# Moving the context copies from ScalarE to VectorE, and the first context of a phase out of the pair before it

## The chip, the cores and the metric

The kernel runs on one core of a Trainium2 chip. Its time is the device time of one execution, in microseconds (us). The chip's engines each have a queue of instructions of their own: TensorE (PE in the profile, PEld its weight loads), VectorE (DVE), ScalarE (ACT), GpSimd (POOL) and SyncE (SP), which here issues all DMAs.

## The reference, cut to what matters

Four attention layers work on `x` (32 x 56 x 160) and a shared context (32 x 1500 x 96). Each has a short part (a small attention, over 48 context tokens or over `x` itself) and, in three of them, a cross attention over all 1500 context rows with 20, 8 and 20 heads:

```
q = x @ wq ; k = ctx @ wk ; v = ctx @ wv
sim = einsum(q, k) * scale        # 32 x heads x 56 x 1500
out = softmax(sim) @ v @ wo + x
```

Two layers end in a gated feed-forward. The result is `x` after the last layer.

## The kernel before

The kernel folds `wq wk'` and `wv wo` into products per head (`w_m`, `w_n`), so that scores are queries (96 wide) times the context, and outputs are probabilities times the context. It needs three forms of a batch element's context: `ctx_raw`, as loaded (125 partitions, 12 chunks of 96 columns); `ctx_hi` and `ctx_lo`, `ctx_raw` rounded to fp32r and the remainder, for the outputs; `ctxT_hi` and `ctxT_lo`, the same of its transpose, for the scores.

Work is staged in three phases (`ph` 0, 1, 2, with 20, 8 and 20 heads), and in each in 16 pairs of batch elements (`b` = 0, 1). Every engine runs the same schedule, written by the helper `schedule(eng, side, main)`:

- `main(t, b)` is the cross attention of one batch element: 12 chunks times 3 (phase 1: 1) groups of heads. A block is three score matmuls (L1143 to L1145), two exponentials on ScalarE (L1841, L1843), the subtraction `p_lo = p - p_hi` on GpSimd (L1614) and three output matmuls (L1158 to L1160), which run three blocks behind. Each block has two slots: 72 slots a batch element in phases 0 and 2, 24 in phase 1.
- `side` holds the other steps: `pre` (the short part, a chain of dependent steps over all engines), `context` (transposes L1068, copies to `ctxT_hi` L1783, subtraction `ctxT_lo` L1442), `queries` (L1045, L1762, L1420), `maxima`, `post` and `normalise`.
- `weave` puts the steps of a `lane` between the slots of `main` by a position that comes from a table of costs (`PARTS`). A part's positions are the same on all engines; an engine that has nothing to do in it (`Idle.nothing`) passes over it. VectorE has no `main`, so it takes its steps in the order of their positions.

`maxima(t, b)` finds a bound of the scores of each query. TensorE makes score pieces of 125 x 500 (L1086), 27 a batch element (phase 1: 12), in three PSUM banks (phase 1: two); VectorE reduces each to its maximum (`mpiece`, L1458 or L1455), which sets the bank free; one more reduction makes `mneg` (L1463), TensorE transposes it (L1091), and VectorE writes it into rows of `q_hi` (L1468). The scores of that batch element wait for this. In the same part ScalarE copies `ctx_raw` to `ctx_hi` in three pieces of 125 x 384 (L1798), placed by `HI_AT` behind pieces 2, 6 and 10 (1, 3, 5 in phase 1), and GpSimd makes `ctx_lo` from each in two subtractions (L1593). When these and the transposes are done, SyncE loads the next `ctx_raw`.

In a pair, the steps of b = 1 are woven into `main(t, 0)` and those of the next pair's b = 0 into `main(t, 1)`. In the last pair of phases 0 and 1 the next phase's first `pre` and `context` take that place (`ahead`). Then come `normalise` and `post` of the last pair, the prologue of the next phase (48 heads' products over all phases, L721 to L742), and `begin`: the first `queries` and `maxima`, with no `main` beside them.

Of the kernel before, what the change touches and what calls it, by code (L numbers as in the profile page):

```python
# [21 lines left out]
ACT = mybir.ActivationFunctionType  # L22
# [113 lines left out]
def xattn_stack(nc, a, sel, hmask, hmask32, out):  # L136

    es = ExitStack()
    with es:
# [244 lines left out]
        def got(name, t, k):  # L384

            return sg[name](t, k)
# [7 lines left out]
        def per(name, t):  # L394

            return sg[name].counts[t.ph]
# [25 lines left out]
        def schedule(eng, side, main):  # L422
# [99 lines left out]
            def pair(t, first=False, last=False):  # L522
                norm = [] if first else [apart(side.normalise(t + (-1), 1))]
                parts = before(t)
                end = [] if first else [part("post", side.post, t + (-1))]
                end += [part("hand", side.hand, t)]
                if not last:
                    pre_a, pre_b = cut(*part("pre", side.pre, t + 1), CUT[t.ph])
                    end += [pre_a]
                if t.ph == 1:  # L530

                    end = end if first else end[1:] + end[:1]
                    weave(main(t, 0, first=first), lane(parts, 0.0, TAIL - 1), lane(end, 0.0, 1), *norm)
                else:
                    weave(main(t, 0, first=first), lane(parts + end), *norm)
                lanes = []
                if not last and t.ph == 1:

                    lanes = [lane(before(t + 1, ()), 2.0, TAIL), lane([pre_b], 0.0, TAIL)]
                elif not last:  # L540
                    lanes = [lane(before(t + 1, pre_b), 0.0, TAIL)]
                elif t.ph < 2:
                    u = At(t.ph + 1, 0, ahead=True)
                    lanes = [lane([part("pre", side.pre, u), part("context", side.context, u, 0)],
                                  3.0 if t.ph else POST[0] + 6.0)]
                weave(main(t, 1, last=last), *lanes, apart(side.normalise(t, 0)))

            for ph in range(3):
# [1 line left out]
                side.prologue(ph)  # L550
                t = At(ph, 0)
                if ph:
                    begin = [part("queries", side.queries, t),
                             part("maxima", side.maxima, t, 0)]
                else:
                    begin = before(t, part("pre", side.pre, t, first=True))
# [621 lines left out]
        def _(dve):  # L1178
            V = nc.vector

            class side(Idle):
# [264 lines left out]
                def maxima(t, b):  # L1446
                    tiles, wide = MAX_TILES[t.ph]
                    for k in range(tiles):
                        for r in range(NPIECE):
                            n = NPIECE * k + r  # L1450
                            yield 2 + n
                            dve.wait_ge(*got("mp_psum", t, NPIECE * tiles * b + n + 1))
                            if t.ph == 1 and r == NPIECE - 1:

# [166 lines left out]
        def _(act):  # L1621
# [3 lines left out]
            class side(Idle):  # L1625
# [158 lines left out]
                            .then_inc(*sig("cth_ready"))  # L1784

                @staticmethod
                def maxima(t, b):

                    for j, n in enumerate(HI_AT[t.ph]):
                        yield 1.5 + n  # L1790
                        if j == 0:
                            act.wait_ge(*got("cr_loaded", t, 16 * (b + 1)))
                            if b == 0 and t.it:

                                act.wait_ge(*got("pv_done", t, -(per("pv_done", t) // 2)))
                            elif b:
                                act.wait_ge(*got("pv_done", t, 0))
                        A(ctx_hi[:, b, 4 * j:4 * j + 4, 0:DC],  # L1798
                          ctx_raw[:, 4 * DC * j:4 * DC * (j + 1)].rearrange("p (c d) -> p c d", c=4), ACT.Copy)\
                            .then_inc(*sig("ctx_hi"))  # L1800

                @staticmethod
                def post(t, last=False):
                    if t.ph == 1:
                        return
# [86 lines left out]
```

## Time and profile before

| | before |
|---|---|
| median of 3 runs | 5798.43 us (5794.77 to 5804.56) |
| profiled execution, its own time | 5794.77 us |
| its span, first to last instruction | 5793.0 us |
| mean granted TensorE clock | 0.973 |
| busy: TensorE, its weight loads | 95%, 79% |
| busy: VectorE, ScalarE, GpSimd | 47%, 55%, 53% |

Busy is the share of the span in which an engine works on an instruction; it is a mean over stages of different kinds. Durations and waits are of the profiled execution. `L1458` is line 1458 of the kernel. Waits are idle time of an engine just before an instruction, put down to what released it.

### The profile page before, as it was taken

How to read it: one execution, taken by the hardware profiler on the slowest of the kernel's cores; microseconds unless marked ns; L12 is line 12 of the kernel's file. 1: busy time of each engine (PE TensorE's matmuls, PEld its weight loads, DVE VectorE, ACT ScalarE, POOL GpSimd, SP SyncE). 2: the span in 40 equal slices, each digit the busy share in tenths (PEclk: the TensorE clock that was granted, in tenths of full speed). 3: DMA queues.
4: the chain of work that ended last, by engine and by line, in shares of the span. 5: the costliest groups of instructions: out<-in, count | busy, mean ns of one | idle time of the engine just before them, and what ended most of it. 6: DMA issues, size and time to landing. Idle time of an engine off the chain costs nothing.

```text
span 5793.0 us, 92358 instructions
## 1 busy us (share of the span) xinstructions
PE 5497.8 (95%) x34224; PEld 4549.4 (79%) x34224; DVE 2717.1 (47%) x4883; ACT 3213.8 (55%) x7568; POOL 3077.4 (53%) x3472
## 2 busy tenths in 40 slices
PE   6999999999999999998999999899999999999998
PEld 5778878878888778786777777688888888888887
DVE  2444444444444444443555555354444555445452
ACT  1455555555555555554555556266666666666665
POOL 0355554554444555553555556166666666666665
PEclk9899999999999999997999999699999999999998
DMA  2000000000000000000111111100000000000000
GB/s 58 13 18 14 17 17 17 17 17 13 15 13 18 18 17 17 14 22 17 28 34 28 32 30 32 28 21 17 18 21 17 22 21 21 17 18 21 17 21 12
DMA packets 85965, 119.98 MB, mean 21 GB/s; under 512 B 42814, under 2 KB 65194, under 8 KB 85514
## 3 DMA queue, kind: packets, MB, share of 16 engines
q1 hardware_dynamic: 85514, 114.07, 6.9%
q8 instruction: 271, 4.44, 0.3%
q14 instruction: 180, 1.47, 0.1%
HBM read 109.56 MB, written 4.46 MB: 20 GB/s over the span
## 4 chain that ended last, share of the span: by engine, by line
PE 69%; DVE 16%; ACT 8%; DMA 3%; POOL 2%; issue 2%; SPq 0%; ACTq 0%; POOLq 0%; DVEq 0%
PE ps_c L703 14%; PE ps_c L1086 6%; PE ps_s L1143 6%; DVE mpiece L1458 6%; PE ps_s L1145 5%; PE ps_s L1144 5%; PE ps_u L1158 5%; PE ps_u L1159 5%; PE ps_u L1160 5%; PE ps_c L1104 3%; DVE uT L1485 2%; ACT p_hi L1843 2%; POOL p_lo L1614 2%; ACT p L1841 2%; PE ps_c L909 1%
## 5 line engine op out<-in xcount | busy, mean ns | idle before, releaser
L1614 POOL TENSOR_TENSOR p_lo<-p,p_hi 125x448 fp32r<-125x448 f32 (+2 forms) x2688 | 2701.5, 1014 | 2256.2 <-ACT p_hi L1843 1619.3
L1841 ACT ACTIVATE p<-ps_s 125x448 f32<-125x448 f32 (+2 forms) x2688 | 1325.0, 493 | 1715.5 <-PE ps_s L1145 1517.1
L1843 ACT ACTIVATE p_hi<-ps_s 125x448 fp32r<-125x448 f32 (+2 forms) x2688 | 1321.2, 492 | 0.0
L1458 DVE TENSOR_REDUCE mpiece<-ps_c 125x1 f32<-125x500 f32 (+1 forms) x1984 | 1231.4, 670 | 116.5 <-PE ps_c L1086 107.9
L1143 PE MATMUL ps_s<-q_hi,ctxT_hi 105*125 105x448 f32 (+3 forms) x2688 | 1001.7, 373 | 36.7 <-ACT p_hi L1843 29.4
L1158 PE MATMUL ps_u<-p_hi,ctx_hi 125*97 125x448 f32 (+2 forms) x2688 | 957.1, 356 | 2.4 <-POOL p_lo L1614 2.3
L1144 PE MATMUL ps_s<-q_lo,ctxT_hi 96*125 96x448 f32 (+2 forms) x2688 | 921.0, 343 | 0.0
L1145 PE MATMUL ps_s<-q_hi,ctxT_lo 96*125 96x448 f32 (+2 forms) x2688 | 918.9, 342 | 0.0
L1159 PE MATMUL ps_u<-p_hi,ctx_lo 125*96 125x448 f32 (+2 forms) x2688 | 910.9, 339 | 0.0
L1160 PE MATMUL ps_u<-p_lo,ctx_hi 125*97 125x448 f32 (+2 forms) x2688 | 910.3, 339 | 0.0
L1086 PE MATMUL ps_c<-ctxT_hi,q_hi 96*125 96x500 f32 (+1 forms) x2112 | 828.3, 421 | 68.8 <-DVE mpiece L1458 53.7
L1143 PEld LDWEIGHTS ps_s<-q_hi,ctxT_hi 105*125 105x125 f32 (+2 forms) x2688 | 504.2, 188 | 181.0 <-ACT p_hi L1843 69.4
L1086 PEld LDWEIGHTS ps_c<-ctxT_hi,q_hi 96*125 96x125 f32 (+1 forms) x2112 | 393.6, 187 | 237.7 <-DVE mpiece L1458 145.2
L1144 PEld LDWEIGHTS ps_s<-q_lo,ctxT_hi 96*125 96x125 f32 (+1 forms) x2688 | 509.8, 190 | 46.8
L1145 PEld LDWEIGHTS ps_s<-q_hi,ctxT_lo 96*125 96x125 f32 (+1 forms) x2688 | 510.3, 190 | 35.5
L1159 PEld LDWEIGHTS ps_u<-p_hi,ctx_lo 125*96 125x96 f32 (+1 forms) x2688 | 442.6, 165 | 93.5
L1160 PEld LDWEIGHTS ps_u<-p_lo,ctx_hi 125*97 125x97 f32 (+1 forms) x2688 | 438.6, 163 | 82.2
L1158 PEld LDWEIGHTS ps_u<-p_hi,ctx_hi 125*97 125x97 f32 (+1 forms) x2688 | 441.3, 164 | 45.0 <-issue 7.0
L1593 POOL TENSOR_TENSOR ctx_lo<-ctx_raw,ctx_hi 125x192 fp32r<-125x192 f32 x576 | 329.1, 583 | 130.9 <-ACT ctx_hi L1798 130.9
L703 PE MATMUL ps_c<-hT,w_m 80*96 80x112 f32 x3072 | 331.5, 268 | 7.2 <-ACT hT L1644 5.9
L703 PEld LDWEIGHTS ps_c<-hT,w_m 80*96 80x96 f32 x3072 | 321.4, 170 | 17.6 <-issue 10.6
L1420 DVE TENSOR_TENSOR q_lo<-ps_c,q_hi 96x224 fp32r<-96x224 f32 x192 | 74.3, 387 | 493.9 <-ACT q_hi L1762 493.9
(228 smaller groups left out, 5845.8 us busy)
## 6 DMA issues: line engine op xcount, KB each, us to landing
ctx_raw<-in_ctx SPq DMA_DIRECT2D x96, 562.5 KB
pT<-recs SPq DMA_DIRECT2D x32, 490.0 KB, 3.6
w_area<-recs SPq DMA_DIRECT2D x32, 490.0 KB, 3.6
w_area<-recs SPq DMA_DIRECT2D x32, 196.0 KB, 3.7
cs<-in_ctx SPq DMA_DIRECT2D x192, 6.0 KB, 2.9
x_between<-x_out SPq DMA_DIRECT2D x32, 80.0 KB
x_in<-x_between SPq DMA_DIRECT2D x32, 80.0 KB
w_area<-in_L_xattn_wq SPq DMA_DIRECT2D x2, 800.0 KB, 5.9
```

The source lines that it names most:

```text
L703: z = mm(dst, lhsT(i), rhs(i), start=(first and i == 0), stop=(last and i == 1))
L1086: mm(C(0, wide, n % banks(t), 0, PIECE), q_hi[0:DC, b, wide * k:wide * k + wide], ctxT_hi[0:DC, b, PIECE * r:PIECE * r + PIECE], start=Tru ...
L1143: mm(dst, ctxT_hi[0:rows_, b, k], q_hi[0:rows_, b, q], start=True, stop=False)
L1144: mm(dst, ctxT_hi[0:DC, b, k], q_lo[:, b, q], start=False, stop=False)
L1145: mm(dst, ctxT_lo[:, b, k], q_hi[0:DC, b, q], start=False, stop=True).then_inc(*sig("sc_psum"))
L1158: mm(dst, ctx_hi[0:kp, cb, c, :], p_hi[0:kp, k % RING, 0:w], start=(c == 0), stop=False)
L1159: mm(ps_u[0:DC, g, 0:w], ctx_lo[0:kp, cb, c, :], p_hi[0:kp, k % RING, 0:w], start=False, stop=False)
L1160: mm(dst, ctx_hi[0:kp, cb, c, :], p_lo[0:kp, k % 3, 0:w], start=False, stop=(c == NC - 1)).then_inc(*sig("pv_done"))
L1458: z = V.tensor_reduce(mpiece[0:wide, k, r:r + 1], C(0, wide, n % banks(t), 0, PIECE), AX.X, ALU.max)
L1614: P.tensor_tensor(p_lo[0:kp, k % 3, 0:w], p32[0:kp, k % 2, 0:w], p_hi[0:kp, k % RING, 0:w].bitcast(F32), ALU.subtract).then_inc(*sig("pl_r ...
L1841: A(p32[0:kp, k % 2, 0:w], ps_s[0:kp, k % 2, 0:w], ACT.Exp, scale=DH[t.ph] ** -0.5)
L1843: A(p_hi[0:kp, k % RING, 0:w], ps_s[0:kp, k % 2, 0:w], ACT.Exp, scale=DH[t.ph] ** -0.5)\
```

## The change

It has two parts. The three copies `ctx_hi<-ctx_raw` of each batch element are taken from ScalarE's `maxima` and put into VectorE's, ahead of the reduction with the number that `HI_AT` names; two of the waits that ScalarE had before them are dropped. And in the last pair of phases 0 and 1 only `pre` of the next phase is left, while its `context` is put at the head of `begin`, behind the prologue; `pre` starts at slot 26 in phase 0 as before, and at slot 16 + 4 = 20 in place of 3 in phase 1.

```diff
                 elif t.ph < 2:
-                    u = At(t.ph + 1, 0, ahead=True)
-                    lanes = [lane([part("pre", side.pre, u), part("context", side.context, u, 0)],
-                                  3.0 if t.ph else POST[0] + 6.0)]
+                    lanes = [lane([part("pre", side.pre, At(t.ph + 1, 0, ahead=True))], POST[t.ph] + (4.0 if t.ph else 6.0))]
                 weave(main(t, 1, last=last), *lanes, apart(side.normalise(t, 0)))
...
                 if ph:
-                    begin = [part("queries", side.queries, t),
+                    begin = [part("context", side.context, t, 0), part("queries", side.queries, t),
                              part("maxima", side.maxima, t, 0)]
...
                             yield 2 + n
+                            if n in HI_AT[t.ph]:
+                                j = HI_AT[t.ph].index(n)
+                                if j == 0:
+                                    dve.wait_ge(*got("cr_loaded", t, 16 * (b + 1)))
+                                    if t.ph == 1 and b == 0 and t.it:
+                                        dve.wait_ge(*got("pv_done", t, -(per("pv_done", t) // 2)))
+                                V.tensor_copy(ctx_hi[:, b, 4 * j:4 * j + 4, 0:DC],
+                                              ctx_raw[:, 4 * DC * j:4 * DC * (j + 1)].rearrange("p (c d) -> p c d", c=4))\
+                                    .then_inc(*sig("ctx_hi"))
                             dve.wait_ge(*got("mp_psum", t, NPIECE * tiles * b + n + 1))
...
-                @staticmethod
-                def maxima(t, b):
-                    for j, n in enumerate(HI_AT[t.ph]):
-                        yield 1.5 + n
-                        if j == 0:
-                            act.wait_ge(*got("cr_loaded", t, 16 * (b + 1)))
-                            if b == 0 and t.it:
-                                act.wait_ge(*got("pv_done", t, -(per("pv_done", t) // 2)))
-                            elif b:
-                                act.wait_ge(*got("pv_done", t, 0))
-                        A(ctx_hi[:, b, 4 * j:4 * j + 4, 0:DC],
-                          ctx_raw[:, 4 * DC * j:4 * DC * (j + 1)].rearrange("p (c d) -> p c d", c=4), ACT.Copy)\
-                            .then_inc(*sig("ctx_hi"))
```

## Rows read from the trace of the kernel before

**Rows 1.** The page: busy time of the engines; the chain that ended last, by line.

```profile
PE 5497.8 (95%) x34224; PEld 4549.4 (79%) x34224; DVE 2717.1 (47%) x4883; ACT 3213.8 (55%) x7568; POOL 3077.4 (53%) x3472
PE ps_c L703 14%; PE ps_c L1086 6%; PE ps_s L1143 6%; DVE mpiece L1458 6%; PE ps_s L1145 5%; PE ps_s L1144 5%; PE ps_u L1158 5%; PE ps_u L1159 5%; PE ps_u L1160 5%; PE ps_c L1104 3%; DVE uT L1485 2%; ACT p_hi L1843 2%; POOL p_lo L1614 2%; ACT p L1841 2%; PE ps_c L909 1%
```

**Rows 2.** Groups by line: busy us, mean ns | idle before, releasers.

```profile
L1614 POOL TENSOR_TENSOR p_lo<-p,p_hi 125x448 fp32r<-125x448 f32 (+2 forms) x2688 | 2701.5, 1014 | 2256.2 <-ACT p_hi L1843 1619.3 <-PE ps_u L1160 614.6
...
L1458 DVE TENSOR_REDUCE mpiece<-ps_c 125x1 f32<-125x500 f32 (+1 forms) x1984 | 1231.4, 670 | 116.5 <-PE ps_c L1086 107.9
...
L1143 PE MATMUL ps_s<-q_hi,ctxT_hi 105*125 105x448 f32 (+3 forms) x2688 | 1001.7, 373 | 36.7 <-ACT p_hi L1843 29.4 <-DVE q_hi L1468 3.6 <-DMA w_ff<-in_L_xattn_ff_w 0.8
...
L1798 ACT ACTIVATE ctx_hi<-ctx_raw 125x384 fp32r<-125x384 f32 x288 | 152.2, 531 | 0.0
```

**Rows 3.** Windows over six maxima stretches; columns: length, busy of PE, PEld, DVE, ACT, POOL.

```profile
781.23:798.31 17.08, 17.04 (x89) 13.93 (x87) 16.40 (x27) 9.80 (x25) 13.70 (x17) 1.00 0.14 42
808.69:826.25 17.56, 16.48 (x81) 12.57 (x79) 17.53 (x32) 9.46 (x23) 13.15 (x16) 1.00 0.20 64
2945.14:2955.04 9.90, 9.34 (x46) 6.53 (x45) 9.34 (x17) 5.79 (x15) 8.72 (x11) 1.00 0.21 38
2970.49:2983.07 12.58, 10.88 (x54) 7.68 (x53) 11.02 (x17) 6.51 (x15) 8.55 (x11) 1.00 0.23 58
4364.94:4382.80 17.86, 17.86 (x97) 15.41 (x96) 16.79 (x27) 10.66 (x26) 14.79 (x18) 1.00 0.11 38
4394.35:4414.68 20.33, 20.06 (x103) 16.59 (x104) 18.90 (x32) 12.29 (x31) 17.23 (x21) 1.00 0.17 55
```

**Rows 4.** Waits of the weight loads: us in total, times, longest.

```profile
PEld ps_c L1086 <- DVE mpiece L1458: 145.2, 291, 3.2
PEld ps_s L1143 <- ACT p_hi L1843: 69.4, 148, 2.0
```

**Rows 5.** Two copies of VectorE, from SBUF and from PSUM: duration ns min/median/max.

```profile
L1205 DVE COPY x_mid<-x_in x48: 225/244/1185, 62.2 to 5577.2; 128x160 f32<-128x160 f32 x48
...
L1311 DVE COPY oz<-ps_c x16: 324/325/325, 80.5 to 2444.7; 128x160 f32<-128x160 f32 x16
```

**Rows 6.** Groups of VectorE by shape: busy us, mean ns | idle before.

```profile
L1239 DVE TENSOR_REDUCE ssum<-sm 128x20 f32<-128x1120 f32 x32 | 42.2, 1319 | 39.1 <-ACT sm L1651 39.1
...
L1239 DVE TENSOR_REDUCE ssum<-sm 128x24 f32<-128x384 f32 x16 | 8.8, 553 | 9.9 <-ACT sm L1651 9.9
...
L1485 DVE TENSOR_TENSOR uT<-uT,w_area 97x448 f32<-97x448 f32 x96 | 94.3, 984 | 58.1 <-DMA w_area<-recs 57.8
...
L1235 DVE TENSOR_TENSOR sm<-ps_u,smx 128x448 f32<-128x448 f32 x15 | 9.4, 624 | 0.5
```

**Rows 7.** Timeline of one copy beside GpSimd: start us, us, instruction.

```profile
2839.79 3.61 POOL L1614 TENSOR_TENSOR p_lo<-p,p_hi 124x448 fp32r<-124x448 f32 x3 [1.09 <-ACT p_hi L1843]
...
2841.09 1.19 DVE L1205 COPY x_mid<-x_in 128x160 f32<-128x160 f32 x1 [2.18 <-DMA x_in<-x_between]
```

**Rows 8.** GpSimd's `ctx_lo` (L1593): all its waits, us and times.

```profile
  ACT ctx_hi L1798: 130.9, 3
```

**Rows 9.** Timeline at the end of phase 1 (VectorE and TensorE).

```profile
3634.58 0.24 DVE L1205 COPY x_mid<-x_in 128x160 f32<-128x160 f32 x1 [4.48 <-POOL vb_s L1580]
...
3667.89 0.60 PE L1068 MATMUL ps_c<-ident,ctx_raw 125*96 125x125 f32 x4 [0.36 <-ACT hT L1644]
...
3670.20 1.26 DVE L1442 TENSOR_TENSOR ctxT_lo<-ps_c,ctxT_hi 96x500 fp32r<-96x500 f32 x2 [0.38 <-ACT ctxT_hi L1783]
...
3670.43 0.36 PE L1158 MATMUL ps_u<-p_hi,ctx_hi 124*97 124x448 f32 x1
...
3671.04 0.36 PE L1158 MATMUL ps_u<-p_hi,ctx_hi 124*97 124x448 f32 x1
```

**Rows 10.** Windows: last main of phase 1; prologue. Ahead of DMA: granted clock.

```profile
3629.00:3673.70 44.70, 36.78 (x211) 28.12 (x210) 16.14 (x28) 19.89 (x40) 18.42 (x20) 0.89 0.18 46
3675.40:3774.40 99.00, 85.86 (x350) 60.89 (x351) 33.90 (x61) 19.63 (x65) 7.15 (x10) 0.50 0.04 10
```

## The prediction

> **What bounds the kernel now.** I read the page's totals and its chain first [rows 1], then the instructions grouped by line [rows 2], then windows over the stretches in which the moved copies run [rows 3], and the list of waits of TensorE's weight loads [rows 4].
>
> TensorE is busy 95% of the span, so over the whole kernel it is the bound, and VectorE at 47% looks like an engine with room. That average is the trap of this case. The chain that ended last passes through the `mpiece` reductions for 6% of the span [rows 1], some 350 us, which an idle engine would not show. The windows say where: [rows 3] are the "maxima stretches" (first reduction of a batch element to the one that makes `mneg`) of b = 0 and b = 1 of one pair in each phase. In them VectorE is busy 16.40 of 17.08, 17.53 of 17.56, 9.34 of 9.90, 11.02 of 12.58, 16.79 of 17.86 and 18.90 of 20.33 us. Its idle time is thus 0.68, 0.03, 0.56, 1.56, 1.07 and 1.43 us. TensorE can only be three score pieces ahead of it (two in phase 1, L1084), and its weight loads already wait 145.2 us in 291 places for a reduction [rows 4]. There are 16 pairs a phase, so each of the six windows stands for 16 stretches.
>
> ScalarE, which does the copies now, is busy 54.5 of the six windows' 95.3 us, and its share of TensorE's waits is small: weight loads wait 69.4 us for `p_hi` [rows 4], of which the matmuls themselves feel 29.4 us [rows 2].
>
> **Part 1: 288 copies `ctx_hi<-ctx_raw` go from ScalarE to VectorE.** Three for each of 96 batch elements, before the reductions 2, 6, 10 (1, 3, 5 in phase 1), which lie inside the stretches.
>
> *Price of one, free.* ScalarE takes 152.2 us for the 288, 0.53 us each [rows 2]. VectorE's is not in the trace. An SBUF copy of 128x160 has a median of 244 ns, the same shape from PSUM 325 ns [rows 5]. Reductions give one column per 1.04 ns ((1319 - 553) / (1120 - 384) [rows 6]); the copy's 81 ns less over 160 columns is half of 160 x 1.04, so SBUF to SBUF it moves two columns in the time of one. For 384 columns that is 244 + 224 x 0.52 = 0.36 us. If the new copy (its output is fp32r) doesn't do that, it is like the 384-column reduction, 0.56 us.
>
> *Price of one, blocked.* The same 128x160 copy also took up to 1185 ns [rows 5]. That one is in [rows 7]: it started at 2841.09 inside GpSimd's `p_lo` subtractions, and ended, 0.94 us late, between two of them. I read it as a copy that has to wait until GpSimd's instruction is over. A `uT` multiplication with both inputs in SBUF shows it too: 984 ns against 624 ns for as many columns with one input in PSUM, 0.36 us more on the mean [rows 6]. In the stretches GpSimd is busy 76.1 of 95.3 us, 80% [rows 3]. A wait of half of 0.94 us in 80% of cases is 0.38 us, less where little of the instruction is left; I take 0.29 us, so 0.65 us a copy. Bounds: 0.36 us, and 0.36 + 0.94 = 1.30 us.
>
> The Trainium skill, page SBUF — State Buffer, section Who interferes with whom, has this as a rule: a VectorE copy that uses two ports takes the pair that it shares with GpSimd for a whole instruction, and whoever comes second is blocked entirely, not slowed. By that rule every copy that finds GpSimd at work waits; by the opposite reading (the 1185 ns an accident) the sum below would be its lower end. The trace agrees with the rule in the rows just named.
>
> *What it costs.* Three copies add D = 1.95 us to a stretch. What VectorE's idle time takes up is free; the rest delays the reductions that follow, these hold the PSUM banks, and TensorE waits with all its score and output matmuls queued behind the next piece (L1085), or at the latest for `mneg` (L1090). D less the idle time: 1.27 + 1.92 + 1.39 + 0.39 + 0.88 + 0.52 = 6.37 us a set of six, times 16 is **102 us**. At 0.36 us a copy (D = 1.08) the same sum is 1.98 x 16 = 32 us, at 0.56 us (D = 1.68) 4.7 x 16 = 75 us, at 1.30 us (D = 3.9) 18.1 x 16 = 289 us. I choose the value between by the `uT` row, which is contended in the same stretches. This time isn't given back later, since TensorE bounds what lies between the stretches.
>
> *What it gives.* ScalarE gets 152 us back, almost all of it where it has 43% idle. The floor is 0, the ceiling the 29.4 us that matmuls wait for `p_hi`; most of these waits can't be due to copies that sit in the stretches, so I take **-4 us**.
>
> *Order of the queue.* GpSimd's `ctx_lo` comes behind the copies and waits for them; its 130.9 us of waiting for them are 3 waits in all, so there is none in the steady state [rows 8]. A copy that ends up to 1 us later than now can make it wait, with `p_lo` behind it. I cost that at nothing, because GpSimd has 20% idle in the stretches; without that cover it is a rival. The waits dropped for b = 1 cost nothing: TensorE executes in order, so a piece that is there implies the earlier outputs.
>
> **Part 2: the first context of phases 1 and 2 comes after the prologue.** Now it is woven into the last pair: in phase 2's case from 3667.89 to 3671.46 (3.6 us [rows 9]), of which TensorE spends some 1.6 us. After the change no main matmul covers it, and `queries` waits for its last `ctxT_lo`. It costs 3.6 us and returns 1.6 us, twice: 4 us, up to 10 us if the clock is low there; I take **+5 us**.
>
> **Part 3: `pre` of phase 2 starts at slot 20 of 24 instead of 3.** Its chain of dependent steps runs from the `x_mid` copy at 3634.58 to 3667.89, 33.3 us, with the main blocks woven into it [rows 9]. TensorE was busy 36.78 of that main's 44.70 us [rows 10]. Now ten of twelve blocks run ahead of the chain: three matmuls take 0.61 us (3670.43 to 3671.04 [rows 9]), so ten blocks of six take 12.2 us, the chain by itself, about 31 us, follows, and 1.8 us of outputs: 45 us against 44.70 - 1.6 without context. That is +2 us at full clock. But TensorE will be idle half of that chain. In the prologue behind it the granted clock is 0.50, with TensorE busy in spurts [rows 10]. The chain's own matmuls are at most 36.78 - 12 x 1.22 - 1.6 = 20.5 us; at 1.2 GHz all the time they would take as much again. Bounds +2 and +22 us; I take **+7 us**, near the lower, since the clock of that main was 0.89 with the chain in it. For phase 0 the start stays at 26 and only the spacing changes: nothing.
>
> **Sum.** 102 - 4 + 5 + 7 = +110 us on the span of 5793.0 us: 5903 us. The profiled run's time was 1.8 us above its span and the median of the runs 3.7 us above that, so I predict 5908 us, 1.9% slower.
>
> **Rivals.**
> - *No blocking.* The copies take 0.36 or 0.56 us whatever GpSimd does: +32 or +75 us instead of 102, so 5838 or 5881 us. For it: the median of the SBUF copies in [rows 5] is the free one. Against it: these run outside the stretches, where GpSimd is busy only about half of the time.
> - *GpSimd is dragged along.* A late copy stops `ctx_lo` and with it `p_lo`, then ScalarE's next exponential (L1840) and TensorE's scores. For it: GpSimd is 80% busy and each blocked copy also makes its next instruction wait. 0.3 us at each of 288 copies is 86 us more: 5994 us. Against it: idle time of GpSimd in the stretches is 19 us of 95.
> - *Faster.* The copies fall into VectorE's idle time and ScalarE's relief is what remains. It decides if VectorE's cost is below 29 - 12 = 17 us, that is, if a copy costs under 0.3 us and the idle time lies exactly where the copies are. Then 5793 - 29 + 12 + 5 = 5781 us. For it: the six windows' idle time, 5.33 us, would nearly hold 18 copies of 0.3 us. Against it: in phase 0, b = 1 there is 0.03 us.
> - *No difference*: the same with smaller relief, about 5798 us.
>
> **Chances.** Forecast (blocked copies, banks late) 0.63; no blocking 0.12; GpSimd dragged 0.10; faster 0.09; no difference 0.06. Within 0.2% (12 us) a measurement of this kernel can't tell a change. The first three are slower: 0.85; same 0.06; faster 0.09. The range reaches from just under the no-blocking case to a little above the dragged one, 5825 to 6010 us; it leaves out the faster cases and mean copies above 0.95 us.
>
> **What would show it.** In the changed profile: `ctx_hi<-ctx_raw` on VectorE, 288 times, with a minimum of about 0.36 us, a mean near 0.65 us and a maximum above 1.2 us. The six stretches longer by 0.4 to 1.9 us, those of phase 0 the most, VectorE's idle time in them near zero. Weight loads of L1086 waiting for `mpiece` 145 us before, some 240 us after. Waits for `p_hi` little changed. The last main of phase 1 a few us longer at a lower granted clock. I am wrong if the copies' mean is right and the stretches don't grow (the lag is absorbed), or if GpSimd's waits for `ctx_hi` appear in the steady state.

## The result and the profile after

| | before | after |
|---|---|---|
| median of 4 runs each, same chip | 5801.5 us | 5894.75 us (5889.82 to 5896.51) |
| profiled execution, its own time | 5794.77 us | 5887.77 us |
| its span | 5793.0 us | 5886.0 us |
| mean granted TensorE clock | 0.973 | 0.971 |

The changed kernel is slower: ratio 1.016, 95% interval 1.0142 to 1.0177, which is 93 us on the medians and 93.0 us on the spans. In the changed kernel most lines have moved by a few: the reductions are L1466, the score pieces L1084, the score matmuls L1141, the copies L1457, `ctx_lo` L1601, `p_lo` L1622, the `cs` transposes L748.

The page of the changed kernel, the two rows that answer to [rows 1]:

```profile
PE 5530.6 (94%) x34224; PEld 4544.8 (77%) x34224; DVE 2818.9 (48%) x5171; ACT 3097.9 (53%) x7280; POOL 3117.4 (53%) x3472
PE ps_c L701 14%; DVE mpiece L1466 9%; PE ps_s L1141 5%; PE ps_s L1143 5%; PE ps_s L1142 5%; PE ps_c L1084 4%; PE ps_u L1156 4%; PE ps_u L1158 4%; PE ps_u L1157 4%; PE ps_c L1102 3%; POOL p_lo L1622 2%; DVE ctx_hi L1457 2%; DVE uT L1493 2%; ACT p_hi L1835 2%; ACT p L1833 2%
```

Busy shares hardly move (VectorE 47 to 48%). The chain does: the reductions have 9% of it instead of 6%, and the copies themselves 2%. Groups by line, in the columns of [rows 2]; the last row is that of the moved copies:

```profile
L1622 POOL TENSOR_TENSOR p_lo<-p,p_hi 125x448 fp32r<-125x448 f32 (+2 forms) x2688 | 2729.4, 1024 | 2215.3 <-ACT p_hi L1835 1623.4 <-PE ps_u L1158 574.8
...
L1141 PE MATMUL ps_s<-q_hi,ctxT_hi 105*125 105x448 f32 (+3 forms) x2688 | 999.1, 372 | 35.5 <-ACT p_hi L1835 29.1 <-DVE q_hi L1476 3.6
...
L1457 DVE CAST ctx_hi<-ctx_raw 125x384 fp32r<-125x384 f32 x288 | 164.7, 572 | 0.0
```

The copies take 572 ns on the mean. Their spread, and that of GpSimd's `p_lo` (each row from the view of its tile: ns min/median/max, first and last start in us):

```profile
L1457 DVE CAST ctx_hi<-ctx_raw x288: 342/491/1333, 170.9 to 5758.5; 125x384 fp32r<-125x384 f32 x144
```

```profile
L1622 POOL TENSOR_TENSOR p_lo<-p,p_hi x2688: 648/1141/1840, 191.3 to 5845.4; 125x448 fp32r<-125x448 f32 x128, 125x224 fp32r<-125x224 f32 x55, 124x448 fp32r<-124x448 f32 x9
```

Windows over the same six stretches as in [rows 3], of the changed kernel:

```profile
790.99:809.42 18.43, 17.33 (x89) 13.98 (x87) 18.24 (x30) 8.57 (x22) 13.72 (x17) 1.00 0.13 39
819.81:838.62 18.81, 16.95 (x81) 12.48 (x79) 18.78 (x34) 8.23 (x20) 13.29 (x16) 1.00 0.18 59
2987.00:2997.03 10.03, 9.62 (x46) 6.56 (x45) 9.67 (x19) 4.58 (x12) 9.63 (x11) 1.00 0.17 25
3013.99:3026.14 12.15, 10.99 (x54) 7.63 (x53) 11.14 (x21) 5.62 (x12) 9.66 (x11) 1.00 0.23 46
4434.07:4452.88 18.81, 18.24 (x97) 15.27 (x96) 18.26 (x30) 9.45 (x24) 14.84 (x18) 1.00 0.11 36
4464.43:4485.79 21.36, 20.59 (x103) 16.53 (x104) 20.21 (x35) 11.11 (x28) 17.42 (x21) 1.00 0.15 52
```

Against [rows 3] they are longer by 1.35, 1.25, 0.13, -0.43, 0.95 and 1.03 us. In phase 0 VectorE has next to no idle time left (18.24 of 18.43 us). In phase 1 it is GpSimd that fills up (9.63 of 10.03 us, 8.72 of 9.90 before) and the stretches hardly change. Each window is one of 16. Over all 96 stretches (with `mneg` itself) the sum goes from 1558.0 to 1623.5 us: +36.9 us in phase 0, -2.0 in phase 1, +30.6 in phase 2.

Waits of the changed kernel, in the columns of [rows 4]:

```profile
PEld ps_c L1084 <- DVE mpiece L1466: 220.7, 408, 2.1
POOL ctx_lo L1601 <- DVE ctx_hi L1457: 201.0, 124, 84.1
PE ps_c L1084 <- DVE mpiece L1466: 85.3, 144, 1.7
PEld ps_s L1141 <- ACT p_hi L1835: 69.2, 150, 2.0
PEld ps_u L748 <- DMA cs<-in_ctx: 24.8, 15, 2.3
PE ps_u L748 <- DMA cs<-in_ctx: 18.6, 15, 1.9
```

The weight loads wait 75 us more for reductions, in 408 places instead of 291; the waits for `p_hi` are the same. Two rows are new in kind. GpSimd waits for the copies 124 times instead of 3 [rows 8]; the three longest waits, at the starts of the phases, are 149.5 us of it, so some 52 us are in the steady state. And TensorE waits 18.6 us for `cs`, a small context load of phase 1. The same row before:

```profile
PE ps_u L750 <- DMA cs<-in_ctx: 3.2, 8, 0.6
```

Where the 93 us are, worked out from the starts of the first and last score matmul of each phase (us; spans of one execution each, so a phase has an uncertainty of several us; "between" is the time from the last score matmul of one phase to the first of the next):

| | phase 0 | between | phase 1 | between | phase 2 |
|---|---|---|---|---|---|
| before | 2463.5 | 74.3 | 943.1 | 97.6 | 1983.7 |
| after | 2498.2 | 79.6 | 946.4 | 120.0 | 2010.4 |
| difference | +34.8 | +5.3 | +3.3 | +22.4 | +26.6 |

Phase 1 scatters most: in the five kernels below that keep the copies on ScalarE and SyncE's order as it was, it takes 941.0 to 954.9 us, so a difference of ten us in it can be chance.

### The profile page after: what moved, and what is told of

Its sections match the earlier page's. It is cut to its first block, busy times and chain, and to the rows that moved or that the text cites. A ratio compares the mean times of both kernels' runs of the same rounds, so it can differ in the third digit from the quotient of the medians.

```text
span 5886.0 us, 92283 instructions
## 1 busy us (share of the span) xinstructions
PE 5530.6 (94%) x34224; PEld 4544.8 (77%) x34224; DVE 2818.9 (48%) x5171; ACT 3097.9 (53%) x7280; POOL 3117.4 (53%) x3472
## 4 chain that ended last, share of the span: by engine, by line
PE 62%; DVE 20%; ACT 7%; POOL 3%; DMA 3%; issue 3%; SPq 1%; ACTq 0%; POOLq 0%; DVEq 0%
PE ps_c L701 14%; DVE mpiece L1466 9%; PE ps_s L1141 5%; PE ps_s L1143 5%; PE ps_s L1142 5%; PE ps_c L1084 4%; PE ps_u L1156 4%; PE ps_u L1158 4%; PE ps_u L1157 4%; PE ps_c L1102 3%; POOL p_lo L1622 2%; DVE ctx_hi L1457 2%; DVE uT L1493 2%; ACT p_hi L1835 2%; ACT p L1833 2%
## 5 line engine op out<-in xcount | busy, mean ns | idle before, releaser
L1622 POOL TENSOR_TENSOR p_lo<-p,p_hi 125x448 fp32r<-125x448 f32 (+2 forms) x2688 | 2729.4, 1024 | 2215.3 <-ACT p_hi L1835 1623.4
L1466 DVE TENSOR_REDUCE mpiece<-ps_c 125x1 f32<-125x500 f32 (+1 forms) x1984 | 1229.3, 668 | 86.0 <-PE ps_c L1084 80.4
L1141 PE MATMUL ps_s<-q_hi,ctxT_hi 105*125 105x448 f32 (+3 forms) x2688 | 999.1, 372 | 35.5 <-ACT p_hi L1835 29.1
L1084 PE MATMUL ps_c<-ctxT_hi,q_hi 96*125 96x500 f32 (+1 forms) x2112 | 846.6, 425 | 104.6 <-DVE mpiece L1466 85.3
L1141 PEld LDWEIGHTS ps_s<-q_hi,ctxT_hi 105*125 105x125 f32 (+2 forms) x2688 | 502.2, 187 | 178.6 <-ACT p_hi L1835 69.2
L1084 PEld LDWEIGHTS ps_c<-ctxT_hi,q_hi 96*125 96x125 f32 (+1 forms) x2112 | 392.5, 186 | 310.9 <-DVE mpiece L1466 220.7
L1601 POOL TENSOR_TENSOR ctx_lo<-ctx_raw,ctx_hi 125x192 fp32r<-125x192 f32 x576 | 336.6, 594 | 202.2 <-DVE ctx_hi L1457 201.0
L1418 DVE TENSOR_TENSOR q_lo<-ps_c,q_hi 96x224 fp32r<-96x224 f32 x192 | 74.3, 387 | 487.6 <-ACT q_hi L1770 487.6
```

What stands on the lines that cost most here:

```text
L1084: mm(C(0, wide, n % banks(t), 0, PIECE), q_hi[0:DC, b, wide * k:wide * k + wide], ctxT_hi[0:DC, b, PIECE * r:PIECE * r + PIECE], start=Tru ...
L1141: mm(dst, ctxT_hi[0:rows_, b, k], q_hi[0:rows_, b, q], start=True, stop=False)
L1466: z = V.tensor_reduce(mpiece[0:wide, k, r:r + 1], C(0, wide, n % banks(t), 0, PIECE), AX.X, ALU.max)
L1622: P.tensor_tensor(p_lo[0:kp, k % 3, 0:w], p32[0:kp, k % 2, 0:w], p_hi[0:kp, k % RING, 0:w].bitcast(F32), ALU.subtract).then_inc(*sig("pl_r ...
```

## The experiments

The kernels ran in three batches of four, in the order in which they stand here, except that the two with the swapped loads of SyncE stand together. Ratios are to the runs of the kernel before in the same batch (medians 5801.6, 5802.0 and 5804.5 us, 16 or 17 runs each).

### One part at a time

Four kernels split the change. The first has only the copies on VectorE, the boundaries of phases as before.

```diff
# the change's hunks in VectorE's and ScalarE's maxima, and no others
+V.tensor_copy(ctx_hi[:, b, 4 * j:4 * j + 4, 0:DC], ctx_raw[...]).then_inc(*sig("ctx_hi"))   # VectorE, with its waits
-A(ctx_hi[:, b, 4 * j:4 * j + 4, 0:DC], ctx_raw[...], ACT.Copy).then_inc(*sig("ctx_hi"))     # ScalarE, with its waits
```

> Only part 1: the 288 copies ctx_hi<-ctx_raw on VectorE, the phase boundaries as before. My theory (the lag of VectorE in the maxima stretches is what costs) takes the profile of the changed kernel apart by place: its first-score-to-last-score spans of the three phases are 34.8, 3.3 and 26.6 us longer than before. So this kernel should be 60 to 70 us slower than the one before (ratio 1.011 to 1.012) and the gaps between the phases unchanged. Rival (most of the loss is at the phase boundaries, and the longer phases are a consequence of where the pair's steps fall): under 30 us slower.

Measured: 5874.62 us, ratio 1.0128 (1.0114 to 1.0142), +73 us, a little more than expected. The times between the phases are as before (75.1 and 98.9 us). The 96 stretches are 60.5 us longer: +37.7, -4.1 and +26.9 us in the three phases. Phase 1 is 11.5 us longer (954.6 us) although its stretches are not; the section on the wait for `cs` takes this up.

The second has only the boundaries: `pre` from slot 20 and `context` behind the prologue, with the copies on ScalarE.

```diff
# the change's hunks in lanes and begin, and no others
-lanes = [lane([part("pre", side.pre, u), part("context", side.context, u, 0)], 3.0 if t.ph else POST[0] + 6.0)]
+lanes = [lane([part("pre", side.pre, At(t.ph + 1, 0, ahead=True))], POST[t.ph] + (4.0 if t.ph else 6.0))]
-begin = [part("queries", side.queries, t),
+begin = [part("context", side.context, t, 0), part("queries", side.queries, t),
```

> Only parts 2 and 3: the first context behind the prologue and pre of phase 2 from slot 20; the copies stay on ScalarE. The gaps between the phases grew by 5.3 and 22.4 us in the changed kernel. If the two parts of the change are independent this one is 25 to 30 us slower than before (ratio 1.0045 to 1.005) and adds up with the other to the 93 us of the whole. My prediction had 12 us here. If the late copies also lengthen the boundaries, under 15 us.

Measured: 5824.47 us, ratio 1.0035 (1.0022 to 1.0048), +23 us from this run, less than the 25 to 30 us expected; 19 us (0.0032) from the whole change less the first kernel.

The third and fourth split that once more:

```diff
# third: context alone (begin as in the second kernel)
-lanes = [lane([part("pre", side.pre, u), part("context", side.context, u, 0)], 3.0 if t.ph else POST[0] + 6.0)]
+lanes = [lane([part("pre", side.pre, u)], 3.0 if t.ph else POST[0] + 6.0)]
# fourth: late start alone (begin as before; the context stays behind pre in the lane, so it comes later too)
-                                  3.0 if t.ph else POST[0] + 6.0)]
+                                  POST[1] + 4.0 if t.ph else POST[0] + 6.0)]
```

> Only part 2: the first context of phases 1 and 2 behind the prologue, pre of phase 2 still from slot 3, copies on ScalarE. I predicted +5 us for both boundaries (bounds 4 and 10). The gap between phases 0 and 1, where only this part acts, grew by 5.3 us in the changed kernel, so +5 to +10 us for both. Rival (freeing the last main of its context gives back what begin pays): within 2 us of before.

Measured: 5804.46 us, ratio 1.0004 (0.9995 to 1.0013), within 3 us of before: nearer the rival than my +5 us. In its profile the last pair of phase 1 is shorter (54.6 us against 60.7) and the time behind it longer (102.2 us against 97.6), so what `begin` pays is for the most part given back.

> Only part 3: pre (and the context behind it) of phase 2 from slot 20 in place of 3. The last main of phase 1 took 44.7 us before and 58.3 us in the changed kernel; I predicted +7 us. If the late start is the cause, this is 12 to 18 us slower than before, with a granted clock of 0.5 over a good part of the chain. If what grew was due to the copies or the context, under 5 us.

Measured: 5817.59 us, ratio 1.0027 (1.0016 to 1.0039), +16 us.

So the parts add up (73 + 19 to 23 against 93), and of the boundaries' share nearly all is the late start of `pre`. Two windows of the fourth kernel, in the columns of [rows 10], over the stretch of low clock in that chain, and from the last score matmul of phase 1 to the first of phase 2:

```profile
3647.90:3688.80 40.90, 28.92 (x134) 21.14 (x135) 12.58 (x20) 8.21 (x15) 3.30 (x5) 0.50 0.00 1
...
3664.96:3782.14 117.18, 94.57 (x412) 67.62 (x411) 39.37 (x70) 21.28 (x64) 4.98 (x9) 0.51 0.03 9
```

The second is 19.6 us longer than before (97.57), and the last pair 3.1 us shorter (57.6 against 60.7), 16.5 us in sum: the chain sticks out behind the last blocks. The first shows the clock in it: 0.50, the lower of TensorE's two levels (1.2 GHz), for 40.9 us.

### Does the blocking between VectorE and GpSimd cost anything by itself?

The copies alone again, each written as a reduction over an axis of one element.

```diff
-V.tensor_copy(ctx_hi[:, b, 4 * j:4 * j + 4, 0:DC], ctx_raw[...].rearrange("p (c d) -> p c d", c=4))
+V.tensor_reduce(ctx_hi[:, b, 4 * j:4 * j + 4, 0:DC], ctx_raw[...].rearrange("p (c d o) -> p c d o", c=4, o=1), AX.X, ALU.max)
```

> The copies alone, on VectorE as in the run with the copies alone (which took 73 us more than the kernel before), but each copy is written as a reduction over an axis of one element; result and place are the same. Theory A (VectorE's occupied time is what costs): a reduction of 384 columns took 0.553 us on the mean before, about what the copies took on the mean after (0.572 us), so the time is within 15 us of the copies alone, +60 to +90 us. Theory B (the stops between a copy and GpSimd's instruction are what costs): the reductions keep a constant 0.55 us, GpSimd's own subtractions are no longer stretched, its waits for the copies fall well below 201 us, and the time is +20 to +55 us. Theory C: a reduction to fp32r is slower than one to fp32, over 0.7 us: above +100 us.

Measured: 5842.95 us, ratio 1.0067 (1.0053 to 1.008), +39 us: theory B's time. The view of the tile in this kernel, and one of the copies in its timeline (VectorE, then GpSimd; start us, us):

```profile
L1459 DVE TENSOR_REDUCE ctx_hi<-ctx_raw x288: 511/543/550, 171.0 to 5707.2; 125x384 fp32r<-125x384 f32 x144
```

```profile
788.91 0.54 DVE L1459 TENSOR_REDUCE ctx_hi<-ctx_raw 125x384 fp32r<-125x384 f32 x1
...
787.67 1.79 POOL L1625 TENSOR_TENSOR p_lo<-p,p_hi 125x448 fp32r<-125x448 f32 x2 [8.16 <-ACT p_hi L1838]
```

GpSimd is at work at 788.91 and the copy takes its 0.54 us all the same, as all 288 do. VectorE is thus occupied for 155.8 us against 160.9 us with the plain copies (those of the first kernel), nearly the same, and yet 34 us are gone (0.0061 of the ratio, uncertain by 0.0019). The mean hid where the plain copies are long: in phases 0 and 2 they take 62.3 and 60.4 us, in phase 1, where VectorE has room, 38.3 us; the reductions take 52 us in each. The gain stands in the same place: phases 0 and 2 are 20.8 and 14.3 us shorter than with the plain copies, phase 1 is 0.6 us shorter (954.0 us). GpSimd's steady waits for the copies fall from 50 to 33 us. TensorE's waits for `cs` fall from 18.8 to 2.1 us, but as phase 1 stays as long as it was, they are no visible part of the gain. The gain is larger than the 18.6 us that VectorE is occupied less in phases 0 and 2; what the rest consists of isn't shown.

For comparison a plain copy in the timeline of the changed kernel, VectorE and then GpSimd:

```profile
795.20 1.33 DVE L1457 CAST ctx_hi<-ctx_raw 125x384 fp32r<-125x384 f32 x1
...
795.16 1.15 POOL L1622 TENSOR_TENSOR p_lo<-p,p_hi 125x448 fp32r<-125x448 f32 x1
796.61 1.07 POOL L1601 TENSOR_TENSOR ctx_lo<-ctx_raw,ctx_hi 125x192 fp32r<-125x192 f32 x2 [0.30 <-DVE ctx_hi L1457]
```

It starts 0.04 us after a `p_lo` and ends at 796.53, 0.22 us after that one's end (796.31). It works the other way too; in phase 1 (same order of engines):

```profile
2989.56 0.35 DVE L1457 CAST ctx_hi<-ctx_raw 125x384 fp32r<-125x384 f32 x1
...
2989.07 1.84 POOL L1622 TENSOR_TENSOR p_lo<-p,p_hi 125x448 fp32r<-125x448 f32 x1
```

Here the copy is free and the subtraction takes 1.84 us instead of 1.15, though its record starts 0.49 us earlier. So it is for most of the second and third copies of a batch element in phase 1: they take 344 to 351 ns on the mean while GpSimd's record has 0.7 to 1.4 us to run. What decides which of the two goes first in such a case the records don't tell.

The Trainium skill, page SBUF — State Buffer, section Who interferes with whom, says that copies and casts of VectorE can take the port pair shared with GpSimd, that whoever comes second waits for the whole instruction, and that a `tensor_reduce` never contends on this chip. This case's runs agree on all three: 1.33 us for the cast, 1.84 us for the subtraction, 0.51 to 0.55 us for all 288 reductions.

### Is it the copies' length at all?

The copies alone, but each of one column in each of its four chunks; the rest of the rounded copy is left out (it keeps the value 1 that GpSimd sets once at the start).

```diff
-V.tensor_copy(ctx_hi[:, b, 4 * j:4 * j + 4, 0:DC], ctx_raw[...])
+V.tensor_copy(ctx_hi[:, b, 4 * j:4 * j + 4, 0:1], ctx_raw[...][:, :, 0:1])
```

> The copies alone, on VectorE, but each of them copies one column of each of its four chunks; the rest of the rounded copy is left out (it is set to 1 once at the start). All waits, signals and places are those of the run with the copies alone. Theory A (VectorE's occupied time is what costs): a copy takes 0.06 to 0.15 us, 0.45 us less than now, and what is left is ScalarE's relief against a small cost: -20 to +15 us. Theory B (the later place in the queue, the lateness of the rounded copy for GpSimd, and the PE's waits for late context loads are what costs): +30 us or more with GpSimd still waiting for the copies by the hundred microseconds.

Measured: 5841.21 us, ratio 1.0063 (1.005 to 1.0076), +37 us. The time is theory B's, the reason neither's. The view of the tile:

```profile
L1459 DVE CAST ctx_hi<-ctx_raw x288: 151/358/1053, 173.0 to 5712.4; 125x4 fp32r<-125x4 f32 x144
```

A copy of 4 columns takes 0.16 us free, but 402 ns on the mean and up to 1053 ns. One of them in this kernel's timeline, VectorE and then GpSimd:

```profile
788.92 0.57 DVE L1459 CAST ctx_hi<-ctx_raw 125x4 fp32r<-125x4 f32 x1
...
787.68 1.79 POOL L1624 TENSOR_TENSOR p_lo<-p,p_hi 125x448 fp32r<-125x448 f32 x2 [8.15 <-ACT p_hi L1837]
```

GpSimd ends at 789.47, the copy at 789.49. Taken by place (phase, batch element of the pair, which of the three), the mean duration against the mean rest of GpSimd's instruction at the copy's start is, at three places, 451 against 414 ns, 813 against 777, 996 against 959: the rest plus 36 or 37 ns. For the full copies of the first kernel it is 515 against 290, 732 against 508, 1165 against 939: the rest plus 225 ns. So what a plain copy costs here is mostly the moment at which it comes, and cutting it to a hundredth leaves half of the 73 us. GpSimd's steady waits are only 8 us in this run (9 waits) and those of TensorE's matmuls for `cs` 3.0 us, so these two are not what remains. The 96 stretches are 40.3 us longer than before, about the whole loss: what remains is VectorE's stops between the reductions.

### What is ScalarE's relief worth?

The kernel before with ScalarE's copies cut to one column a chunk, the rest left out in the same way. A copy then takes 217 ns in place of 531.

```diff
-A(ctx_hi[:, b, 4 * j:4 * j + 4, 0:DC], ctx_raw[...], ACT.Copy)
+A(ctx_hi[:, b, 4 * j:4 * j + 4, 0:1], ctx_raw[...][:, :, 0:1], ACT.Copy)
```

> The kernel before, with each copy on ScalarE cut to one column of each of its four chunks (the rest of the rounded copy is left out, set to 1 once at the start). It measures what ScalarE's relief is worth by itself: the prediction took 4 us with a ceiling of 29 us. If it is worth what I took: -2 to -8 us. If ScalarE's copies delay the exponentials: -15 to -29 us. If the copies fill idle time only: within 2 us.

Measured: 5805.39 us, ratio 1.0006 (0.9998 to 1.0015). No gain: the interval leaves room for 1 us. ScalarE's copies fill idle time: the 0.31 us that each of them is shorter buys nothing.

### The wait for `cs`

SyncE's queue issues, in order, the second `load_context` of a pair, which waits for GpSimd's last `ctx_lo` of the first batch element, and then `load_x` with the next pair's `x_in` and `cs`. Late `ctx_lo` thus holds loads that don't need it. Two kernels swap them, one with the copies on VectorE, one on ScalarE.

```diff
-load_context(t, 1)
 if not last:
     load_x(t + 1)
+load_context(t, 1)
```

> The copies alone, with SyncE issuing the next pair's x_in and cs loads ahead of the second context load, which waits for GpSimd's late ctx_lo. If TensorE's and its weight loads' waits for cs (18.6 and 24.8 us in the changed kernel, 3.2 and 8.9 us before) are time lost because of that queue, they go and the time is 8 to 20 us below the copies alone, nearly all of it in phase 1. If these waits only take the place of others, the time stays within 4 us of the copies alone. If the second context then comes late, phases 0 and 2 grow.

Measured: 5845.38 us, ratio 1.0074 (1.006 to 1.0087): 29 us below the copies alone, more than expected. Phase 1 takes 928.7 us instead of 954.6, and 14 of its 16 pairs are within 57.2 and 57.7 us, where they had been 57.6 to 62.9. No wait for `cs` is left in the list.

> The kernel before, copies on ScalarE, with SyncE issuing the next pair's x_in and cs loads ahead of the second context load. With the copies on VectorE this order gave 29 us, 26 of them in phase 1 (954.6 to 928.7 us), where all pairs became alike. Theory A (phase 1 waits for cs before the change too; 943.1 us there, pairs between 58.2 and 60.4): phase 1 falls to 925 to 930 us and the time is 12 to 18 us below before. Theory B (the wait comes only from VectorE's late copies): the waits for cs were 3.2 us on the matmuls before, so at most 3 us are gained.

Measured: 5787.8 us, ratio 0.997 (0.9958 to 0.9981), 17 us below before. That is theory A's time. Its phase 1 is not theory A's: 938.0 us and not 925 to 930, 5 us less than in the profile of the kernel before. The pairs of phase 1, 56.5 to 60.7 us before, become 58.0 in 12 of 16. So SyncE's order cost time in the kernel before already, though only 3.2 us of TensorE's idle time carried the name of `cs`.

The difference of the differences is what the copies themselves lose by it: they cost 0.0128 of the ratio in the old order and 0.0104 in the new one (1.0074 - 0.997), so 60 us whatever the order, and 14 us through SyncE's queue. These are uncertain by some 10 and 13 us, so the second is only just clear of nothing. Two readings of the profiles agree with them. The 96 stretches are longer with the copies by 60.5 us in the old order and by 60.3 us in the new one. And the first 15 pairs of phase 1 are 9.2 us longer with the copies in the old order (891.7 against 882.5 us), 10.3 us shorter in the new one (865.5 against 875.8).

That it is `cs` that does it isn't shown, since the swap moves `x_in` as well. With the copies as reductions and with the copies of 4 columns the waits for `cs` are 2.1 and 3.0 us, and those 15 pairs still take 890.8 and 891.0 us. This kernel is the fastest of the study.

### Other places for the copies

The three copies at the end of VectorE's context step, ahead of the first reduction.

```diff
+yield 2 + NPIECE          # in VectorE's context(t, b), behind the last ctxT_lo
+... the waits of the copies, then
+for j in range(3):
+    V.tensor_copy(ctx_hi[:, b, 4 * j:4 * j + 4, 0:DC], ctx_raw[...]).then_inc(*sig("ctx_hi"))
```

> The copies are on VectorE, but the three of a batch element are made at the end of its context step, ahead of the maxima stretch; all else is the kernel before. Theory A (the copies cost because they stand between reductions that TensorE waits for): the time is within +15 us of before, the stretches are as long as before, and the weight loads wait about 145 us for the reductions instead of 215. Theory B (it is the switch of engine that costs, wherever the copies stand, for instance by stopping GpSimd's subtractions): +50 us or more. Theory C: the copies wait for the outputs of the batch element before, and VectorE with them: above +100 us.

Measured: 5907.95 us, ratio 1.0177 (1.0164 to 1.0191), +103 us, worse than between the reductions. The time is that of theories B and C, but VectorE shows no wait ahead of the copies, as C would have it, and the stretches of b = 0 speak against B. Windows over three stretches of this kernel (phase 0, b = 0 and b = 1; phase 1, b = 0), and the part of the second in which the clock fell:

```profile
795.82:812.91 17.09, 17.05 (x89) 13.93 (x87) 16.41 (x27) 8.58 (x22) 13.68 (x17) 1.00 0.14 42
825.04:843.53 18.49, 16.84 (x75) 13.26 (x75) 17.66 (x31) 7.00 (x17) 12.03 (x15) 0.91 0.18 60
3001.12:3011.01 9.89, 9.31 (x46) 6.53 (x45) 9.34 (x16) 4.57 (x12) 8.71 (x11) 1.00 0.24 40
...
826.10:829.50 3.40, 3.40 (x12) 2.80 (x11) 2.75 (x6) 0.64 (x2) 2.21 (x5) 0.50 0.02 5
```

For b = 0 the stretch is as long as before (17.09 and 9.89 us), as theory A has it. Nearly the whole loss is with b = 1. Its steps are woven into `main(t, 0)`, and these halves of the pairs are longer than before by 40.4, 36.7 and 30.9 us in the three phases; the other halves, with the steps of b = 0, by 1.5, -0.2 and 3.5 us. So the early place was free for b = 0 and badly chosen for b = 1. Its timeline, VectorE and then TensorE:

```profile
821.53 1.85 DVE L1442 TENSOR_TENSOR ctxT_lo<-ps_c,ctxT_hi 96x500 fp32r<-96x500 f32 x3
823.29 1.83 DVE L1454 CAST ctx_hi<-ctx_raw 125x384 fp32r<-125x384 f32 x3
825.04 2.42 DVE L1471 TENSOR_REDUCE mpiece<-ps_c 125x1 f32<-125x500 f32 x4
...
823.25 0.66 PE L1086 MATMUL ps_c<-ctxT_hi,q_hi 96*125 96x500 f32 x2
823.75 0.27 PE L1143 MATMUL ps_s<-q_hi,ctxT_hi 105*125 105x224 f32 x1
...
825.75 0.52 PE L1086 MATMUL ps_c<-ctxT_hi,q_hi 96*125 96x500 f32 x1 [1.51 <-DVE mpiece L1471]
```

The context step stands directly before the first reduction. All three score pieces are made by 823.9, the copies hold the first reduction back by 1.83 us, and TensorE stands for 1.51 us. Behind that stop the granted clock is 0.50 from 826.10 to 829.50. In phase 0 it falls in this half of ten of the 16 pairs; in the kernel before it does so in one. Over the whole kernel the time at 0.50 is 428.8 us against 317.3 before. An estimate from these: 111.5 us more at half the clock cost at most 56 us, if TensorE was busy in all of it. How the 103 us divide into the stops and the clock isn't shown. The idle time of VectorE that I had meant lies 3.4 us earlier, ahead of `q_lo`.

The same with SyncE's two calls swapped:

```diff
# the two diffs above, of SyncE and of VectorE's context
-load_context(t, 1)
 if not last:
     load_x(t + 1)
+load_context(t, 1)
```

> Both: the copies ahead of the stretch and SyncE's x_in and cs loads first. If the two effects are independent, its time is that of the early copies less what the other order of SyncE gives on the kernel before. If the early copies' cost is a late context load that the order of SyncE hides, it is lower than that sum.

Measured: 5914.28 us, ratio 1.0187 (1.0173 to 1.0202). Not the sum of the two effects, which would be 1.0147: with the copies early, SyncE's order gives nothing. Phase 1 takes 978.3 us, 979.6 without the swap: the queue isn't what holds it here. The early copies are the likely cause, as TensorE's matmuls wait for reductions 49.3 us in its first 15 pairs (32.7 before), but no run separates them.

### How far must `pre` stick out?

The kernel before, `pre` from slot 12 instead of 3 (the change has 20).

```diff
-                                  3.0 if t.ph else POST[0] + 6.0)]
+                                  12.0 if t.ph else POST[0] + 6.0)]
```

> The kernel before, with pre of phase 2 starting at slot 12 of 24 (3 before, 20 in the change, where it alone cost 16 us: the gap between the last score matmul of phase 1 and the first of phase 2 grew by 19.6 us, the last pair shrank by 3.1 us, and the stretch at half clock grew by 31 us). Theory A (what costs is the part of the 33 us chain that sticks out behind the last block): from slot 12 some 24 us of blocks are left to cover it, a slot being about 2 us, so 9 us or less stick out: +0 to +6 us. Theory B (once TensorE's clock has fallen in the chain, everything behind it is slow whatever the start): +10 to +16 us.

Measured: 5810.55 us, ratio 1.0012 (1.0003 to 1.0021), +6 us, the upper end of theory A: 9 slots later cost 6 us, 17 slots later 16 us. The number is theory A's, the place isn't. The time behind the last score matmul of phase 1 is 99.3 us against 97.6, so hardly anything sticks out. It is the last pair that is longer, 69.1 us against 60.7, with the clock at 0.50 from 3648.5 to 3672.4. Part of that may be chance: with the short copies on ScalarE the same pair took 66.0 us.

## Why the prediction came out as it did

The predicted time, 5908 us, is 13 us above the median; the direction, the mechanism (copies among the reductions, some of them blocked by GpSimd, banks set free late) and the order of the costs hold. Single terms don't, and that the sum came so near is luck: they offset each other.

- **Price of a copy: right, a little high.** 0.65 us predicted, 0.572 measured; 0.342 us free (0.36), 1.333 us at most (above 1.2). The reading of [rows 5] to [rows 7], that such a copy ends only when GpSimd's instruction has ended, is shown by the copies of 4 columns and by the reductions.
- **What the copies cost the stretches: the term that was mis-sized.** 102 us predicted; the six windows give 4.28 x 16 = 68 us, all 96 stretches 65.5 us, the runs 60 us (the experiment on `cs`). Two steps failed. The first is one D of 1.95 us for all stretches: the copies take 0.65 us in phase 0 and 0.67 in phase 2 of the changed kernel, but 0.40 us in phase 1, where the blocking falls on GpSimd. So phase 1 has +0.13 and -0.43 us in place of +1.39 and +0.39; by its 32 stretches that is -2 us where 28 were predicted. The second is to put the delay of a stretch at D less its idle time. In phase 0 D was right and the stretches grew by 37 us where this rule gives 51; in phase 2 by 31 where it gives 22. The reductions show it without any blocking: at 0.54 us each the rule gives 71 us (an estimate, by the same six idle times), and the kernel was 39 us slower. What takes up the rest isn't shown. Why the b = 1 stretch of phase 1 gets shorter I didn't settle; it is 12.15 us with either order of SyncE.
- **ScalarE's relief: -4 us predicted, nothing measured.** The waits for `p_hi` stayed (69.4 and 69.2 us), as predicted; the relief should have been zero by the same argument.
- **GpSimd not waiting in the steady state: this step failed.** Its waits for `ctx_hi` appear, 121 of them and 52 us, which I had named as a sign that I am wrong. The idle time that was to hide them is there for `p_lo` (TensorE's scores don't wait more for `p_hi`), but not for what stands last in that row: SyncE's queue, with `x_in` and `cs` behind `load_context`. I had followed GpSimd's lateness to the compute engines and not to SyncE; this costs some 14 us, with the uncertainty given above.
- **Context after the prologue: +5 us predicted**, 2 to 3 us measured, not distinguishable from nothing. I had allowed the last main to give back 1.6 us; in the profile of that kernel the last pair is 6.1 us shorter.
- **`pre` late: +7 us predicted, +16 measured**, within the bounds of +2 and +22. I had 12.2 us of blocks, 31 us of chain and 1.8 us of outputs. The same three parts in the changed kernel:

```profile
3677.30:3694.43 17.13, 15.19 (x72) 12.33 (x72) 1.86 (x5) 11.80 (x25) 15.05 (x14) 1.00 0.28 76
3694.43:3733.05 38.62, 25.47 (x120) 18.39 (x121) 11.37 (x21) 6.47 (x12) 3.70 (x6) 0.50 0.00 0
3733.05:3735.60 2.55, 2.52 (x7) 1.39 (x5) 0.00 (x0) 0.00 (x0) 0.00 (x0) 0.53 0.00 0
```

  The chain is 7.6 us longer than I took it, the part ahead of it 4.9 us: eleven blocks ran there and not ten, and the first begins 1.8 us into the window. The step that failed is the choice near the lower bound by the clock of 0.89 in [rows 10]: that clock was granted with blocks beside the chain. Without them it is 0.50, and groups of matmuls of the chain are busy up to 1.9 times as long. Two groups in the last main of phase 1, before and then in the changed kernel:

```profile
L1017 PE MATMUL ps_c<-kvb,qo 80*64 80x448 f32 (+3 forms) x16 | 3.1, 406 | 0.0
...
L771 PE MATMUL ps_c<-ident,sm 128*128 128x128 f32 x10 | 1.3, 278 | 1.9 <-ACT sm L1651 1.9
...
L1015 PE MATMUL ps_c<-kvb,qo 80*64 80x448 f32 (+3 forms) x16 | 5.9, 677 | 2.4 <-DVE vb_s L1268 2.4
...
L769 PE MATMUL ps_c<-ident,sm 128*128 128x128 f32 x10 | 2.4, 426 | 2.5 <-ACT sm L1659 2.5
```

Together: predicted 102 - 4 + 5 + 7 = 110 us; measured 60 in the stretches, 14 through SyncE's queue, 3 and 16 at the boundary of phases, 93 us. The forecast lay near because the stretches were taken 42 us too dear (102 against 60) and the context 2 us, while the queue (14 us) and the late `pre` (9 us) were taken too cheap and a relief (4 us) was counted that isn't there.

The rivals: "no blocking" (5838 or 5881 us) is out by its mechanism, although 5881 us is not far; the reductions show what no blocking would be, 0.54 us each and +39 us, about half of what that rival's sum gives. "GpSimd is dragged along" holds in part: it is stopped, but TensorE's scores don't wait longer for `p_hi` (69.2 us); what reaches TensorE goes through SyncE's queue. "Faster" and "no difference" needed a relief that isn't there.

## What to carry to other kernels

Read an engine's room in the stretch in which the work will stand and not in its share of the span: VectorE at 47% was full between the reductions, and the first place I tried outside them was free for one batch element of a pair and on the path for the other. Beside a busy GpSimd a copy from SBUF to SBUF can cost what is left of GpSimd's instruction (1.33 us in place of 0.34); writing it as a reduction over an axis of one made it 0.54 us each time and took 34 of 73 us away. And read the queue that issues the loads as well: small loads behind one that has to wait cost some 17 us in the kernel before, and swapping two calls (ratio 0.997) gave more than the relief of ScalarE, which measured nothing.

## What the runs showed of the hardware that was not expected

- A copy of 4 columns (0.16 us free) took up to 1.05 us beside GpSimd: where it was blocked, the rest of GpSimd's instruction plus 0.03 to 0.04 us; a blocked copy of 384 columns (0.34 us free), the rest plus 0.22 us.
- The blocking goes both ways: a `p_lo` of 1.15 us took 1.84 us with a copy inside it.
- The granted clock of TensorE was 0.50 from 826.10 to 829.50 behind a stop of 1.51 us in the middle of a busy main; in the kernel with such stops (the early copies) the mean clock was 0.964 instead of 0.973.
